# The second layer's LayerNorm, transposes, q/k/v products and rotations of the first sequence, placed between the last steps of the first layer

## The diff under test

Five buffers of the second layer get addresses in the part of the memory that the experts' buffers have used, and the rest of the second layer's buffers is put in another order, with `kept_above` as a spacer. The first eight products of the second layer's ring go to banks 0, 1 and 6 (`EARLY_BANKS`), the others to 5, 6 and 7 as before; the semaphores that tell that a product has been taken belong to the ring's slot and no longer to the bank. The row statistics and the low part of the weights are taken after steps (7, 5) and (7, 6), the power for the row deviation on GpSimd after (7, 6), the normalisation in (7, 7). `point(i, j, n)` places the transposes, products and rotations inside `attend(PAIRS, 0..3)`. The loads of `b2` and `wout1`, and GpSimd's `memset` of `epsv` and `pack`, wait for the last projections instead of the last sum. `product`, `evacuate`, `rotate`, `low_rows` and their like are moved up in the source without a change to their arithmetic; `product` of kind `out` waits for `l1_ld` itself.

```diff
+EARLY, EARLY_BANKS = 8, (0, 1, 6)
+PAST_EARLY = 6464
...
+def ring_slot(task):
+    return NUMBER[task] % RING
...
 def ring_bank(task):
-    return RING_AT + NUMBER[task] % RING
+    return EARLY_BANKS[ring_slot(task)] if NUMBER[task] < EARLY else RING_AT + ring_slot(task)
...
+        early = ExitStack()      # after the routing buffers, before the experts'
+        phase[0] = early
+        xnb = sb("xnb", [P, ST, D])
+        xTb_hi = sb("xTb_hi", [P, KC, S], F32R)
+        xTb_lo = sb("xTb_lo", [P, KC, S], F32R)
+        wq1_hi = sb("wq1_hi", [P, KC, 3 * D], F32R)
+        wq1_lo = sb("wq1_lo", [P, KC, 3 * D], F32R)
+        early.close()
...
 sync:
-            sp.wait_ge(combined, GATHERS)
-            sp.wait_ge(out_add, STEPS)
+            sp.wait_ge(proj_ps, 2 * STEPS)
+            sp.wait_ge(v_ps, STEPS)
             sp.dma_start(b2[:], a["b2"]).then_inc(l1_ld, 16)
             sp.dma_start(wout1[:], a["wout1"]).then_inc(l1_ld, 16)
...
 gpsimd, in iteration(i), after attend(i, j, **extra):
+                    if (i, j) == (PAIRS - 1, PER - 2):
+                        row_deviation(0)
...
             attend(PAIRS, 0, False)
-            row_deviation(0)
-
-            pool.wait_ge(combined, GATHERS)
-            pool.wait_ge(out_add, STEPS)
-            pool.wait_ge(prep_done, 1)
+            pool.wait_ge(proj_ps, 2 * STEPS)
+            pool.wait_ge(v_ps, STEPS)
             nc.gpsimd.memset(epsv[:], LN_EPS).then_inc(eps_set, 1)
             nc.gpsimd.memset(pack[:, :, HD1:32], 0.0).then_inc(eps_set, 1)
...
 scalar, in attend, behind the exponentials:
+                if g == STEPS:
+                    for kc in range(KC):
+                        evacuate(("xT", 0, kc))
...
 scalar, in iteration:
+                    if (i, j) == (PAIRS - 1, PER - 3):
+                        act.wait_ge(wraw_ld, 16 * (PAIRS + 1))
+                        nc.scalar.copy(wq1_hi[:], wraw[:]).then_inc(w_high, 1)
...
             attend(PAIRS, 0, False)
-
-            act.wait_ge(wraw_ld, 16 * (PAIRS + 1))
-            nc.scalar.copy(wq1_hi[:], wraw[:]).then_inc(w_high, 1)
             attend(PAIRS, 1, False)
...
+            for n in range(2):
+                evacuate(("v", 0, n))
             act.wait_ge(table_ld, TABLES)
             act.wait_ge(tern_rdy, 1)
             act.wait_ge(eps_set, 2)
-            for task in LEAD:
-                if task == ("turn", 0, 0, 0):
-                    head_deviation(0)
-                evacuate(task)
+            head_deviation(0)
+            for n in range(2):
+                evacuate(("turn", 0, 0, n))
...
 vector, point(i, j, n):
+                if (i, j, n) == (PAIRS - 1, PER - 1, 3):
+                    normalise(0)
+                if (i, j, n) == (PAIRS, 0, 6):
+                    low_rows(0)
+                if (i, j, n) == (PAIRS, 1, 6):
+                    dve.wait_ge(table_ld, TABLES)
+                    dve.wait_ge(combined, GATHERS)
+                    rotate(0, 0)
+                if (i, j, n) == (PAIRS, 1, 4):
+                    rotate(0, 1)
+                if (i, j, n) == (PAIRS, 2, 5):
+                    rotate(0, 2)
+                    rotate(0, 3)
+                if (i, j, n) == (PAIRS, 3, 4):
+                    head_means(0)
...
 vector, attend, before combine_rows:
+                point(i, j, 6)
...
+            def low_weights():
+                dve.wait_ge(w_high, 3 * PAIRS + 1)
+                v.tensor_tensor(wq1_lo[:], wraw[:], low(wq1_hi[:]), ALU.subtract).then_inc(prep_done, 1)
+
+            def first_statistics():
+                dve.wait_ge(out_add, PER * PAIRS - 6)
+                dve.wait_ge(combined, ST * TOPK)
+                row_statistics(0)
+
+            chores.update({(PAIRS - 1, PER - 3): first_statistics, (PAIRS - 1, PER - 2): low_weights})
...
             attend(PAIRS, 0, False)
-            dve.wait_ge(combined, GATHERS)
...
-            attend(PAIRS, 1, False)
-
-            dve.wait_ge(out_add, STEPS - 4)
-            row_statistics(0)
-            dve.wait_ge(w_high, 3 * PAIRS + 1)
-            v.tensor_tensor(wq1_lo[:], wraw[:], low(wq1_hi[:]), ALU.subtract).then_inc(prep_done, 1)
-            normalise(0)
-            for j in range(2, LAST_STEP - STEPS + 1):
+            for j in range(1, LAST_STEP - STEPS + 1):
                 attend(PAIRS, j, False)
-            dve.wait_ge(table_ld, TABLES)
...
-            low_rows(0)
-            for t in range(ST):
-                rotate(0, t)
-            head_means(0)
             centre_heads()
             head_squares()
             head_variances()
             dve.wait_ge(eps_set, 2)
             pack_heads(0)
-            dve.wait_ge(l1_ld, L1_LOADS)
...
 tensor, point(i, j, n):
+                if (i, j, n) == (PAIRS, 0, 0):
+                    pe.wait_ge(scaled, 2 * STEPS)
+                    pe.wait_ge(swapped, 4 * STEPS)
+                    product(("xT", 0, 0))
+                    product(("xT", 0, 1))
+                if (i, j, n) == (PAIRS, 0, 5):
+                    pe.wait_ge(tern_rdy, 1)
+                    pe.wait_ge(prep_done, 1)
+                    product(("qk", 0, 0))
+                    product(("qk", 0, 1))
+                if (i, j, n) == (PAIRS, 1, 2):
+                    product(("qk", 0, 2))
+                if (i, j, n) == (PAIRS, 1, 5):
+                    product(("qk", 0, 3))
+                if (i, j, n) == (PAIRS, 2, 5):
+                    product(("v", 0, 0))
+                    product(("v", 0, 1))
...
-            pe.wait_ge(prep_done, 1)
-            pe.wait_ge(tern_rdy, 1)
-            pe.wait_ge(table_ld, TABLES)
-            for task in LEAD:
-                product(task)
-            pe.wait_ge(l1_ld, L1_LOADS)
+            pe.wait_ge(out_add, STEPS)
+            for n in range(2):
+                product(("turn", 0, 0, n))
+            for n in range(2):
+                product_taken(pe, ("v", 0, n))
```

More of the change, by code:

```diff
@@ L293, in build @@
         phase[0] = layer1
[L295 to L298, removed]
+        pack = sb("pack", [P, ST * 2 * H1, 32])
+        vaug = [sb(f"vaug{n}", [P, ST, H1, 32]) for n in range(2)]
         r1 = sb("r1", [P, ST, 2 * H1, HD1])
+        r2 = sb("r2", [P, ST, 2 * H1, HD1])
         hsum = sb("hsum", [P, ST, 2 * H1])
         hvar = sb("hvar", [P, ST, 2 * H1])
[L302 to L306, removed]
         hstd = sb("hstd", [P, ST, 2 * H1])
@@ L309, in build @@
         epsv = sb("epsv", [P, 1])
-        pack = sb("pack", [P, ST * 2 * H1, 32])
+        wout1 = sb("wout1", [P, KC, D])
+        b2 = sb("b2", [P, D])
         packT = sb("packT", [P, 2, 2, S])
-        vaug = [sb(f"vaug{n}", [P, ST, H1, 32]) for n in range(2)]
         sq = [sb(f"sq{n}", [P, 4, ROUND_COLS[n]]) for n in range(ROUNDS)]
@@ L347, in build @@
         misc_ps, table_ld = sem("misc_ps"), sem("table_ld")
-        taken = {RING_AT + n: sem(f"bank{RING_AT + n}_taken") for n in range(RING)}
+        taken = [sem(f"slot{n}_taken") for n in range(RING)]
         veps1_rdy, rstd1_rdy, xnb_rdy, x1_hi = (sem(n) for n in ("veps1_rdy", "rstd1_rdy", "xnb_rdy", "x1_hi"))
@@ L535, in slot_products, with row_deviation @@
                     nc.gpsimd.tensor_tensor(prod[k % 3][:], hit[:, k], sval[:], ALU.mult).then_inc(slot_made, 1)
+            def row_deviation(b):
+                pool.wait_ge(veps1_rdy, b + 1)
+                nc.gpsimd.tensor_tensor(rstd[:, 0:ST], veps[:, 0:ST], mhalf[:, 0:ST], ALU.pow).then_inc(rstd1_rdy, 1)
             def iteration(i, **extra):
@@ L654, in copy_values, with evacuate @@
                 nc.scalar.copy(vt[j // 2 % 2][:, 2 * n:2 * n + 2, :].rearrange("p t d -> p (t d)"), bank(2)).then_inc(v_rdy, 1)
+            def evacuate(task):
+                kind, b = task[:2]
+                if kind not in ("xT", "v", "turn", "hid", "oT"):
+                    return
+                m = ring_bank(task)
+                product_made(act, task)
+                if kind == "xT":
+                    nc.scalar.copy(xTb_hi[:, task[2], :], bank(m)).then_inc(x1_hi, 1)
+                elif kind == "v":
+                    need(act, a_used, STEPS1 * (b - 1))
+                    if b < 2:
+                        act.wait_ge(ones_set, 2 * (b + 1))
+                    n = task[2]
+                    nc.scalar.copy(vaug[b % 2][:, 2 * n:2 * n + 2, :, 0:HD1], bank(m).rearrange("p (t h d) -> p t h d", t=2, d=HD1)).then_inc(taken[ring_slot(task)], 1)
+                elif kind == "turn":
+                    _, _, gr, n = task
+                    nc.scalar.activation(packT[:, gr % 2, n, :], bank(m), ACT.Identity, bias=lnp[:, 1:2], scale=lnp[:, 0:1]).then_inc(taken[ring_slot(task)], 1)
+                elif kind == "oT":
+                    nc.scalar.copy(oT[:, task[2], :], bank(m)).then_inc(taken[ring_slot(task)], 1)
+                else:
+                    c = task[2]
+                    need(act, h_split, FC * b + c - 1)
```

(200 more changed lines are left out.)

42 lines of the change are left out of this document (9 added, 33 removed).

## The computation

```python
x = x + L0_attn(xn) + L0_ffn(xn)          # first layer
xn = layernorm(x)
proj = xn @ w_qkv                         # 256 -> 3 * 256
q, k, v = split(proj, 3)                  # 16 heads of 16
q = apply_rope(q, cos, sin); k = apply_rope(k, cos, sin)
q = layernorm(q, ln_scale, ln_bias)       # over each head's 16
k = layernorm(k, ln_scale, ln_bias)
a = tril(einsum('bhnd,bhmd->bhnm', q, k) ** 4)
out = einsum('bhnm,bhmd->bhnd', a / sum(a), v) @ w_out
```

## Where the time went without the edit

| | us |
|---|---|
| median of 3 | 1355.34 |
| lowest to highest | 1351.92 to 1361.89 |
| the profiled execution's own time | 1346.25 |
| its span | 1344.5 |

### One profiled run, no edit

How to read it: one execution, slowest core, us unless ns; L and a number is a source line. 1 busy time by engine, 2 the same in 40 slices (tenths; PEclk the granted TensorE clock), 3 DMA queues, 4 the chain that set the end, 5 groups by cost and what they waited for, 6 DMA issues and landing times. The chain is left out here.

```text
span 1344.5 us, 20677 instructions
## 1 busy us (share of the span) xinstructions
PE 1187.3 (88%) x7312; PEld 880.9 (66%) x7312; DVE 874.3 (65%) x1504; ACT 668.4 (50%) x1407; POOL 689.5 (51%) x704
## 2 busy tenths in 40 slices
PE   3958789999999999999999999899976888788785
PEld 2746578777777777777877777667653555555452
DVE  5576746556565566566888867676656656757364
ACT  2436335454454554545344455666525557384642
POOL 1337345555455454555666667577733426253425
PEclk9989889999999999999999999999986889899796
DMA  6000122121311311310131123124300000000001
GB/s 223 1 1 1 33 80 83 56 73 34 121 56 52 108 52 54 106 52 25 47 131 39 32 36 70 29 31 73 40 12 0 1 1 1 1 1 1 1 2 62
DMA packets 27848, 61.33 MB, mean 46 GB/s; under 512 B 5729, under 2 KB 12386, under 8 KB 27490
## 3 DMA queue, kind: packets, MB, share of 16 engines
q1 hardware_dynamic: 18690, 38.58, 8.5%
q0 software_dynamic: 7760, 21.11, 7.4%
q10 hardware_dynamic: 1296, 0.31, 0.1%
HBM read 51.60 MB, written 8.39 MB: 45 GB/s over the span
## 5 line engine op out<-in xcount | busy, mean ns | idle before, releaser
L520 POOL TENSOR_SCALAR pr<-pr,rl 128x128 f32<-128x128 f32 (+3 forms) x256 | 206.0, 818 | 2.3 <-DVE rl L998 1.6
L513 POOL TENSOR_TENSOR qs<-qs,rope_q 128x512 f32<-128x512 f32 x64 | 82.6, 1291 | 224.3 <-ACT qs L678 224.3
L665 ACT ACTIVATE pr<-ps,nmax 128x128 f32<-128x128 f32 (+3 forms) x256 | 132.2, 524 | 131.2 <-DVE nmax L983 131.2
L1483 PE MATMUL ps<-kr,qr 128*128 128x128 f32 (+3 forms) x512 | 176.3, 467 | 0.0
L1540 PE MATMUL ps<-pT,vt 128*128 128x512 f32 (+3 forms) x512 | 151.4, 437 | 13.9 <-DVE pT L1026 12.0
L1540 PEld LDWEIGHTS ps<-pT,vt 128*128 128x128 f32 x512 | 94.3, 191 | 69.4 <-issue 33.3
L983 DVE TENSOR_REDUCE nmax<-ps 128x1 f32<-128x128 f32 (+3 forms) x256 | 114.4, 485 | 37.8 <-PE ps L1484 32.1
L585 POOL TENSOR_SCALAR_AFFINE_SELECT sq<-sq 128x512 f32<-128x512 f32 (+1 forms) x48 | 54.3, 1132 | 163.5 <-ACT sq L735 163.5
L1469 PE MATMUL ps<-wo,ctxT 128*128 128x256 f32 x512 | 126.1, 390 | 13.3 <-DVE acc L961 12.7
L698 ACT COPY ctxT<-ps 128x512 f32<-128x512 f32 x64 | 37.5, 586 | 184.6 <-PE ps L1540 184.6
L993 DVE TENSOR_TENSOR qr<-ps,rope_q 128x512 f32<-128x512 f32 x64 | 44.1, 689 | 128.3 <-ACT qs L678 65.5
(11 more groups left out here) (232 smaller groups left out, 2909.2 us busy)
## 6 DMA issues: line engine op xcount, KB each, us to landing
wgu<-in_wgu SPq DMA_DIRECT2D x32, 384.0 KB, 3.3
wraw<-in_wqkv SPq DMA_DIRECT2D x9, 768.0 KB, 4.4
wdn<-in_wdn SPq DMA_DIRECT2D x32, 192.0 KB, 3.4
expert_rows<-eo POOLq DMA_DIRECT2D x32, 128.0 KB, 3.3
acc<-in_x SPq DMA_DIRECT2D x4, 512.0 KB, 5.9
xn_rows<-xn SPq DMA_DIRECT2D x4, 512.0 KB, 3.4
wo<-in_wo SPq DMA_DIRECT2D x8, 256.0 KB, 2.6
grow<-expert_rows,slot POOLq DMA_INDIRECT x96, 3.8
```

The source lines that it names most:

```text
L513: nc.gpsimd.tensor_tensor(t[:], t[:], table[:, 1, :], ALU.mult).then_inc(crossed, 1)
L520: nc.gpsimd.tensor_scalar(row, row, rl[:, qb:qb + 1], 1.0, ALU.mult, ALU.mult).then_inc(norm_rdy, 1)
L665: nc.scalar.activation(pr[(j - 1) % 2][:, c:c + n], ps[:, 3 * 512 + c:3 * 512 + c + n], ACT.Exp, bias=nmax[:, qb:qb + 1], accum_out=lsum[: ...
L1483: mm(ps[:, 3 * 512 + c:3 * 512 + c + n], qr[:, qb * P:(qb + 1) * P], kr[:, 0:n], start=True, stop=False)
```

## Expected

TensorE was taken to bound the last iteration, GpSimd close behind, then a serial stretch: 20.8 - 8.4 - 0.7 - 1.9 - 1.5 = 8.3 us less. Expected 1347 us, range 1338 to 1355; 79% within 1%.

## Measured

| | before | after |
|---|---|---|
| median of 14 runs, us | 1356.68 | 1346.17 |
| lowest to highest | 1351.92 to 1364.94 | 1341.43 to 1353.74 |
| profiled execution's own time | 1346.25 | 1346.18 |
| its span | 1344.5 | 1344.4 |

The account below looks back on a forecast made before the run.

Parts of the forecast that it names:

- Some 20.8 us leave the chain, and 8.4 us of products come in: Last steps: 5.9 and 14.9 us of serial work move between steps; q/k products (5.6) and values (2.8) delay output products.
- The row deviation costs 1.9 us on GpSimd: End of the step before last: 2.49 us on GpSimd against a 0.58 us wait costs the chain 1.9 us.
- The rest of the early work costs 1.5 us: Nearly full last steps: statistics, weight splits and normalisation on VectorE and ScalarE add an estimated 1.5 us.
- Behind the head means the 13.2 us stay: Head means, centring, squares, variances and packing stay serial, keeping 13.2 us up to the first turn.
- 0.7 had been forecast: Around the head means: the last sum waits behind them or lies beside them, adding 0.7 us.
- The feared other side: Last steps: late GpSimd work, VectorE's extra work and bank waits of inserted products add over 8 us, giving 1359 us.

Follow-up runs that it names:

- the second trace: The kernel before, profiled again with no edit, against its own first trace: 1357.36 us, span 1355.6.

## Afterwards

### Why the prediction came out right, and which of its terms did not

The kernel took 1346.17 us where 1347 had been predicted, with a range of 1338 to 1355. The main cause is the one that was named: the second layer's first sequence needed a serial stretch behind the first layer's last steps, and most of it now runs beside them. From the start of the last attention products of step 64 to the head means it took 31.40 us in one trace of the kernel before and 32.80 in another, and takes 18.61 us now. Of these 12.8 us (14.2 by the second trace), 2.2 (3.6) are TensorE's clock: the kernel before took 29.20 us there once spare matmuls kept the clock up. Another 6.8 us are the statistics, normalisation, transposes and splits done early: with only those early it took 22.39 us. The last 3.8 us are the products, rotations and head means put between the steps. The early work and what now stands behind the head means cost some 5.8 us of it again.

That the sum came so near is luck in part. The work on VectorE and the table load made the saving smaller than forecast, the row deviation and the clock made it larger.

- *Some 20.8 us leave the chain, and 8.4 us of products come in.* The products took what was said: 2.75 us for the first two, 1.38 and 1.39 for the others and 2.87 for the values, 8.39 in all. Net, the part up to the head means lost 12.8 to 14.2 us, where 12.4 had been forecast. With the products, rotations and head means alone put back behind the last sum, the kernel took 1352.27 us, and its trace was 3.2 us longer than with all of the change: 3.8 in front of the head means, less 0.6 because no sum on `acc` stands behind them. So having the first half of the chain done early is worth more than interleaving the products. In that half stood also a memset of GpSimd, behind which ScalarE took the transposes 1.1 us after they had ended; what it cost is not shown by a run of its own.
- *The clock was not in the argument.* The 20.8 us were read off the kernel before as if they were waits, but a part of them was slow matmuls: TensorE had been idle for over half of the 10 us from 985 us on, and the granted clock was 0.83, then 0.66, in one trace, and down to 0.50 in the other. Spare matmuls in the idle stretches of the kernel before, whose results are not used, kept it at 1.00 and took 2.2 to 3.6 us from the time to the head means. In the changed kernel it stays at 1.00 too, and not only because of the interleaved products: with these put back behind the last sum it was 1.00 as well, TensorE being busy 8.5 of the 10 us from 985 us on. The Trainium skill (TensorE: Matmul & The Clock Gate, section "What's actually happening") says that how busy the engine has lately been sets the clock; these traces agree, with 4.5 busy us of 10 where it fell and 9.7 where it stayed.
- *The row deviation costs 1.9 us on GpSimd.* The step in which it stands became 0.73 us longer. The power took 2.49 us in the kernel before, after 9.36 us of idle time, but 1.05 us right behind a row of gathers. The duration of an operation was carried from one place to another.
- *The rest of the early work costs 1.5 us.* This term was too small: with the normalisation the last head's exponentials came 1.92 us later, and the statistics cost up to 1.23, a size that the runs leave open. Put behind the copy of the probabilities it cost as much but for 0.4 us, so it is VectorE's load and not the order: the engine had no gap from the normalisation to the maxima. The four operations had grown from 1.38 us, with GpSimd idle, to 2.47 beside GpSimd's scaling of the probabilities (timeline of VectorE, the kernel before and after):

```profile
985.22 1.38 DVE L1135 TENSOR_SCALAR xnb<-acc,mv,rstd 128x256 f32<-128x256 f32 x4 [0.95 <-POOL rstd L558]
972.67 2.47 DVE L1017 TENSOR_SCALAR xnb<-acc,mv,rstd 128x256 f32<-128x256 f32 x4
```

Moved behind the copy they took 1.93 us, and only their first 0.6 us lay beside that scaling. The Trainium skill (SBUF — State Buffer, section "SBUF: two separate sides") says that VectorE, in an operation that uses two ports or has two inputs in SBUF, and GpSimd share a port pair that the one that starts first holds for a whole instruction, so that the other blocks. The longer operations beside GpSimd agree with it, but whether they are of that kind no run here shows, and none takes GpSimd's work away.

- *Behind the head means the 13.2 us stay.* They became 15.2. The last sum lies in between, 0.6 us, for which 0.7 had been forecast. What was missed is that the square root's table is loaded only when the variances are there: 1.28 us, which the kernel before had hidden beside the head means. Moving three waits ahead of an earlier copy brought back 1.37 us of the stretch. The Trainium skill (ScalarE: Activation LUTs, section "What ACT_TABLE_LOAD costs") gives about 1.28 us for the load, as measured here, and another 1.38 us for a drain; here the whole delay was 1.36 us.

By the first pair of traces the terms add up to 6.95 us, and by the second trace of the kernel before to 8.8; the forecast was 8.3. The timed difference is 10.0 us, 7.5 to 12.5, so the higher of the two fits and the lower lies just below it. What the timing has beyond the traces was not pinned down. Outside the changed stretch the same instructions vary: the third rotation product started between 61.0 and 69.1 us in eight traces of both kernels and their variants, and the part behind the changed stretch took 325.3 to 332.9, with no order by kernel.

The feared other side did not come: the inserted products waited nowhere for a bank (TensorE has no gap from 985.33 to 1001.40 us), and the early work cost 3.9 us in all by the first pair of traces, not over 8.

### What to carry to other kernels

A serial stretch between two layers is worth interleaving with the drain of the first even where its matmuls then delay that drain one for one. Move first what TensorE only waits for (here statistics, row deviation, normalisation and splits): this gave the larger part, and without those waits TensorE kept its clock. Cost the moved operations by the engine that is nearly full where they land, beside the neighbours that they get there, not by their durations where they stood alone. And look at which instruction carries a wait once waits have been moved: here a table load inherited one, and 1.3 us of hidden work came to light.

### What the runs showed of the hardware that was not expected

- The power on a tile of 128 x 4 took 2.49 us on GpSimd after 9.36 us of idle time and 1.05 us right behind DMA issues.
- TensorE's clock fell within a drain that is busy for the most part: with the statistics doubled and with the normalisation moved it went down to 0.73 and 0.77 in one slice of 5 us, behind waits of 2.2 to 2.5 us, and in the changed kernel, with a wait of 2.16 us in the same place, it did not.
- The same instructions at the start of a run differ by several us from execution to execution, with the granted clock: from 40 to 50 us into the run it was 1.00, 0.83 and 0.50 in three traces, and the third rotation product came at 61.0, 65.2 and 67.7 us.
